# Recommendation tower: pairs in one chunk and two, layer 2 inside the next interactions, and an eleventh table looked up late

**Trace summary.** One profiled execution on the slowest core, in us unless ns is written; L12 is line 12 of the kernel. 1 busy time (PEld: TensorE's weight loads), 2 busy tenths in 40 slices (PEclk: granted clock), 3 DMA queues, 4 the chain that ended last, 5 costly groups with the idle time before them and its releaser, 6 DMA issues.

```text
span 111.8 us, 3486 instructions
## 1 busy us (share of the span) xinstructions
PE 93.9 (84%) x1491; PEld 76.1 (68%) x1491; DVE 60.0 (54%) x145; ACT 59.0 (53%) x111; POOL 70.3 (63%) x72
## 2 busy tenths in 40 slices
PE   0569997999999999999777699888987589947792
PEld 0225884775878888888556698678975469936790
DVE  5559929979799999995025321352213252115111
ACT  5099899499999999996302313023410051402121
POOL 3777868777788787777777677767776750000000
DMA  2996899999936796446221112211221120000000
GB/s 56 292 251 157 206 262 307 228 243 230 208 92 205 228 272 148 120 121 171 64 75 53 53 47 67 56 53 47 66 57 51 48 66 10 0 6 6 0 6 1
DMA packets 6643, 12.94 MB, mean 116 GB/s; under 512 B 2840, under 2 KB 3362, under 8 KB 6628
## 3 DMA queue, kind: packets, MB, share of 16 engines
q1 hardware_dynamic: 4579, 8.52, 28.9%
q0 software_dynamic: 2048, 4.20, 14.8%
HBM read 12.70 MB, written 0.01 MB: 114 GB/s over the span
## 4 chain that ended last, share of the span: by engine, by line
PE 65%; DVE 12%; issue 10%; ACT 7%; DMA 3%; SPq 1%; DVEq 0%; ACTq 0%
PE g_bank L341 11%; PE h_both L371 11%; PE g_bank L304 10%; PE g_bank L309 9%; PE h_both L304 5%; PE h_both L309 5%; DVE hot L461 5%; PE x_bank L325 4%; ACT table_hi L537 3%; PE m_bank L382 3%; DMA table<-in_tbl 3%; PE t_bank L382 3%; DVE z_wide L479 3%; DVE table_lo L465 2%; ACT zt L591 2%
## 5 line engine op out<-in xcount | busy, mean ns | idle before, releaser
L266 POOL DMA_INDIRECT rows<-in_tbl,ids_sb x64 | 69.5, 1085 | 20.3 <-issue 18.9
L461 DVE TENSOR_SCALAR hot<-ids_wide,row_of 125x512 fp32r<-125x512 f16 x64 | 27.3, 482 | 4.1 <-ACT ids_wide L564 4.0
L341 PE MATMUL g_bank<-xt 128*27 128x26 f32 x1024 | 13.3, 192 | 6.5 <-issue 5.4
L341 PEld LDWEIGHTS g_bank<-xt 128*27 128x27 f32 x1024 | 11.2, 104 | 9.1 <-issue 8.2
L304 PE MATMUL g_bank<-hot,table_hi 125*128 125x512 f32 x44 | 14.5, 460 | 1.2 <-DVE hot L461 1.0
L465 DVE TENSOR_TENSOR table_lo<-table,table_hi 125x512 fp32r<-125x512 f32 (+1 forms) x20 | 14.5, 723 | 1.4 <-ACT table_hi L537 1.3
L545 ACT ACTIVATE distance<-ids_wide,row_of 125x512 f32<-125x512 f16 x22 | 14.7, 724 | 0.1
L434 ACT COPY z<-z_wide 128x78 f32<-128x78 f32 (+3 forms) x16 | 2.8, 242 | 22.6 <-DVE z_wide L479 22.6
L537 ACT CAST table_hi<-table 125x1024 fp32r<-125x1024 f32 (+1 forms) x10 | 11.3, 1126 | 3.1 <-DMA table<-in_tbl 3.1
L304 PEld LDWEIGHTS g_bank<-hot,table_hi 125*128 125x128 f32 x44 | 8.8, 208 | 5.9 <-DVE hot L461 1.8
L371 PE MATMUL h_both<-zt,w_pairs 128*128 128x128 f32 x96 | 11.8, 279 | 1.0 <-ACT zt L591 0.6
(11 more groups left out here) (52 smaller groups left out, 78.4 us busy)
## 6 DMA issues: line engine op xcount, KB each, us to landing
table<-in_tbl SPq DMA_DIRECT2D x7, 448.0 KB
table<-in_tbl SPq DMA_DIRECT2D x3, 560.0 KB
rows<-in_tbl,ids_sb POOLq DMA_INDIRECT x64, 4.7
ids_wide<-ids_by_table SPq DMA_DIRECT2D x1, 640.0 KB, 9.6
w<-in_W_top SPq DMA_DIRECT2D x1, 512.0 KB
table<-in_tbl SPq DMA_DIRECT2D x7, 52.0 KB
ids_wide<-ids_by_table SPq DMA_DIRECT2D x1, 256.0 KB, 4.7
dense_sb<-in_r_dense_features SPq DMA_DIRECT2D x1, 256.0 KB, 5.8
```

Source lines behind the costliest of these rows:

```text
L266: pool.indirect_dma_start(rows[:, t % RB, place_of[s], :], None, tables[s - 1], bass.IndirectOffsetOnAxis(ids_sb[:, t, s - 1:s], 0),).then ...
L341: mm = pe.matmul(gram[S * j:S * j + F, :, half, i], xt[:, s, 0:F], xt[:, s, 0:M], start=True, stop=True)
L461: nc.vector.tensor_scalar(hot[:, q, c, :], ids_wide[0:TR, i, :], row_of[:, c:c + 1], None, ALU.is_equal).then_inc(hot_ready_v, 1)
```

**Timings so far.**

- time, median of 3: 115.56 us (113.84 to 116.12)
- the profiled execution: 113.73 us, span 111.8 us
- TensorE busy: 93.9 us (84%)
- VectorE, ScalarE busy: 60.0 us, 59.0 us
- GpSimd busy: 70.3 us, last gather issued at 90.5 us
- granted TensorE clock: 1.00 of full speed in all stretches
- lookups; interactions of the first tile: 7.5 to 54.2 us; from 54.9 us

**Task.**

```python
e = stack([tbl_f[ids[:, f]] for f in range(26)], axis=1)       # tables of 1000, 1250, 12500 or 125000 rows
combined = concatenate([dense[:, None, :], e], axis=1)         # 512 x 27 x 128
inter = einsum('bfd,bgd->bfg', combined, combined)
z = concatenate([dense, inter[:, iu, ju]], axis=1)             # the 351 pairs above the diagonal
h = concatenate([z, dense], axis=1)
h = maximum(h @ W_top1 + b_top1, 0)                            # 607 -> 512
h = maximum(h @ W_top2 + b_top2, 0)                            # 512 -> 256
y = h @ W_top3                                                 # 256 -> 1
```

**Patch.** Table 1 (1,250 rows) is looked up too, for tiles 1 to 3 only; tile 0 still gathers it. Its marks are all VectorE's, and its products come between the halves of tile 0's interactions. The pairs are packed in nine bundles instead of eight, the first two of which fill a first chunk of 128 that is turned, copied and multiplied apart from the other two chunks. Layer 2 of a tile goes between the halves of the next tile's interactions, and layer 3 into the second half. In the lookups, VectorE widens the first table's ids, ScalarE one table ahead; the dense features are turned in between the first table's products and placed in `xt` in the same copy as the first table; small filling products run on TensorE while it waits for the ids.

```diff
-    small = [0, 3, 4, 5, 6, 15, 16, 19, 20, 25]
+    small = [0, 3, 4, 5, 6, 15, 16, 19, 20, 25, 1]
-    by_vector = [6, 6, 7, 7, 8, 6, 6, 6, 6, 6]
+    by_vector = [7, 6, 7, 7, 8, 6, 6, 6, 6, 6, 10]
+    LATE = K - 1
-    bundles = [(0, 3), (3, 6), (6, 9), (9, 12), (12, 16), (16, 19), (19, 22), (22, 26)]
-    CUT = 12
+    bundles = [(0, 3), (3, 5), (5, 8), (8, 11), (11, 14), (14, 17), (17, 20), (20, 23), (23, 26)]
+    FIRST = 2
+    CUTS = [(0, 5), (5, 14), (14, 26)]
...
+    def group_of(t, g):
+        return [s for s in groups[g] if t == 0 or s != small[LATE] + 1]
...
+            def fill(n):
+                for _ in range(n):
+                    pe.matmul(h_bank[1][0:F, 0:2], ident[:, 0:F], ident[:, 0:2], start=True, stop=True)
             def spread_ids():
                 pe.wait_ge(consts_ready, 3)
+                fill(28)
...
+                fill(8)
...
             def look_up(i, q):
...
+                if i == LATE:
+                    bank, samples = h_bank[1][:, 0:B - P], slice(P, B)
...
+                    if i == 0 and 1 <= c <= NT:
+                        turn_dense(c - 1)
...
             def interact(t):
...
                     for i in range(16):
+                        if half == 1 and i == 8 and t > 0:
+                            layer3(t - 1)
...
-                        if t > 0:
-                            layer3(t - 1)
-                        turn_next(t, 0)
+                        turn_next(t, 0)
+                        if t < NT - 2:
+                            turn_next(t, 1)
+                        if t == 0:
+                            look_up(LATE, LATE % 2)
+                        if t > 0:
+                            layer2(t - 1, 0)
+                            layer2(t - 1, 1)
...
                 layer1_dense(t)
-                turn_next(t, 1)
-                turn_pairs(t)
-                turn_next(t, 2)
-                layer1_pairs(t)
-                turn_next(t, 3)
-                layer2(t, 0)
-                layer2(t, 1)
+                turn_first_pairs(t)
+                turn_next(t, 2 if t < NT - 2 else 1)
+                layer1_first(t, 0)
+                turn_other_pairs(t)
+                layer1_first(t, 1)
+                turn_next(t, 3 if t < NT - 2 else 2)
+                layer1_others(t)
+                if t == NT - 2:
+                    turn_next(t, 3)
+            layer2(NT - 1, 0)
+            layer2(NT - 1, 1)
             layer3(NT - 1)
...
+            dve.wait_ge(ids_spread, 1)
+            nc.vector.tensor_copy(ids_wide[0:TR, 0, :], spread_bank[0][0:TR, 0:B]).then_inc(first_ids_ready, 1)
...
+            def keep_turned(t):
+                dve.wait_ge(zt_rest_turned, t + 1)
+                nc.vector.tensor_copy(zt[:, 1:ZC, :], zt_rest.rearrange("p (k s) -> p k s", k=ZC - 1),
+                                      ).then_inc(zt_rest_copied, 1)
...
-                if i < SPREAD:
-                    widen(i)
+                if i + 1 < SPREAD:
+                    widen(i + 1)
...
+                if j == 0:
+                    act.wait_ge(dense_turned, NT)
+                    first, n = 0, 2
...
+            def place_late():
+                act.wait_ge(small_summed, K)
+                nc.scalar.copy(xt[:, P:B, small[LATE] + 1], h_bank[1][:, 0:B - P]).then_inc(small_placed, 1)
...
             def pack_pairs(t):
-                act.wait_ge(z_ready, 2 * t + 1)
+                act.wait_ge(z_ready, len(CUTS) * t + 1)
+                for k in range(FIRST):
+                    op = pack(nc.scalar.copy, k)
+                op.then_inc(z_first_packed, 1)
...
+                act.wait_ge(zt_first_turned, t + 1)
+                nc.scalar.copy(zt[:, 0, :], zt_first).then_inc(zt_first_copied, 1)
...
-                if i == 2:
-                    act.wait_ge(dense_kept, 1)
-                    nc.scalar.copy(xt[:, :, 0], x_bank[0][:]).then_inc(dense_placed, 1)
```

More of the change, by code:

```diff
@@ L31, in dlrm_tower @@
     SPREAD = 3
-    REPEATS = [(3, 5), (5, 10)]
+    REPEATS = [(3, 5), (5, 11)]
     TR = 125
     TB = 4
-    small = [0, 3, 4, 5, 6, 15, 16, 19, 20, 25]
+    small = [0, 3, 4, 5, 6, 15, 16, 19, 20, 25, 1]
     K = len(small)
@@ L47, in dlrm_tower @@
     assert all(tables[f].shape[0] == TR * tc for f, tc in zip(small, tc_of))
-    gathered_f = [f for f in range(T) if f not in small]
+    gathered_f = [f for f in range(T) if f not in small[:LATE]]
     groups = [[8, 9, 10, 11], [12, 13, 14, 15], [22, 23, 24, 25], [2, 3, 18, 19]]
@@ L58, in dlrm_tower, with rows_until @@
             place_of[s] = len(place_of)
+    def group_of(t, g):
+        return [s for s in groups[g] if t == 0 or s != small[LATE] + 1]
+    def rows_until(t, g):
+        return sum(len(group_of(u, g)) for u in range(t % RB, t + 1, RB))
     def runs(group):
@@ L67, in runs @@
         return found
-    bundles = [(0, 3), (3, 6), (6, 9), (9, 12), (12, 16), (16, 19), (19, 22), (22, 26)]
-    CUT = 12
-    bundle_at = [sum((b - a) * (M - a) for a, b in bundles[:k]) for k in range(len(bundles) + 1)]
-    ZC = (bundle_at[-1] + P - 1) // P
+    bundles = [(0, 3), (3, 5), (5, 8), (8, 11), (11, 14), (14, 17), (17, 20), (20, 23), (23, 26)]
+    FIRST = 2
+    CUTS = [(0, 5), (5, 14), (14, 26)]
+    widths = [(b - a) * (M - a) for a, b in bundles]
+    bundle_at = [sum(widths[:k]) if k < FIRST else P + sum(widths[FIRST:k]) for k in range(len(bundles) + 1)]
+    FIRST_END = sum(widths[:FIRST])
+    ZC = 3
+    assert FIRST_END <= P and P < bundle_at[-1] <= ZC * P
     def pair_start(f):
@@ L134, in h1_out @@
             return h_bank[c % 2][:, c // 2 * P:c // 2 * P + P]
+        zt_first = t_bank[:, 0:P]
+        zt_rest = m_bank[:, P:3 * P]
         h2_out = [m_bank[:, 0:P], t_bank[:, 3 * P:4 * P]]
@@ L147, in dlrm_tower @@
         ids_spread = sem("ids_spread")
+        first_ids_ready = sem("first_ids_ready")
         ids_wide_ready = sem("ids_wide_ready")
@@ L173, in dlrm_tower @@
         z_ready = sem("z_ready")
+        z_first_packed = sem("z_first_packed")
         z_packed = [sem("z_packed_v"), sem("z_packed_s")]
-        zt_turned = sem("zt_turned")
-        zt_copied = sem("zt_copied")
+        zt_first_turned = sem("zt_first_turned")
+        zt_first_copied = sem("zt_first_copied")
+        zt_rest_turned = sem("zt_rest_turned")
+        zt_rest_copied = sem("zt_rest_copied")
         h1_summed = [sem("h1_summed0"), sem("h1_summed1")]
@@ L185, in wait_for_ids @@
         def wait_for_ids(eng, i):
-            if i < SPREAD:
-                eng.wait_ge(ids_wide_ready, i + 1)
+            if i == 0:
+                eng.wait_ge(first_ids_ready, 1)
+            elif i < SPREAD:
+                eng.wait_ge(ids_wide_ready, i)
             else:
@@ L219, in _ @@
             load_table(0)
+            sp.dma_start(dense_sb[:], dense.rearrange("(p t) d -> p t d", p=P)).then_inc(dense_loaded, 16)
             load_table(1)
@@ L225, in _ @@
             repeat_ids(0)
-            sp.dma_start(dense_sb[:], dense.rearrange("(p t) d -> p t d", p=P)).then_inc(dense_loaded, 16)
             load_table(3)
@@ L264, in _ @@
                 for g in range(NX):
-                    for s in groups[g]:
+                    for s in group_of(t, g):
                         pool.indirect_dma_start(
@@ L283, in spread_ids, with turn_dense @@
                               stop=True).then_inc(ids_spread, 1)
-            def turn_dense():
+            def turn_dense(t):
                 pe.wait_ge(dense_loaded, 16)
-                for t in range(NT):
-                    mm = pe.transpose(x_bank[0][:, t * P:t * P + P], dense_sb[:, t, :], ident[:])
-                mm.then_inc(dense_turned, 1)
+                pe.transpose(g_bank[:, t * P:t * P + P], dense_sb[:, t, :], ident[:]).then_inc(dense_turned, 1)
             def look_up(i, q):
                 pe.wait_ge(hi_ready, i + 1)
[L293 to L298, removed]
+                if i == LATE:
+                    bank, samples = h_bank[1][:, 0:B - P], slice(P, B)
+                else:
+                    j = two_of[i]
+                    if j >= 2:
+                        pe.wait_ge(small_placed, j - 1)
+                    at = 512 if i == 0 else (i - twos[j][0]) * 512
+                    bank, samples = small_bank[j % 2][:, at:at + 512], slice(0, B)
                 for c in range(tc_of[i]):
@@ L314, in turn_group @@
                 n = NX * t + g
-                pe.wait_ge(gathered[t % RB][g], 16 * len(groups[g]) * (t // RB + 1))
+                pe.wait_ge(gathered[t % RB][g], 16 * rows_until(t, g))
                 if n >= 2:
                     pe.wait_ge(x_placed[n % 2], n // 2)
-                elif n == 0:
-                    pe.wait_ge(dense_placed, 1)
                 elif n == 1:
-                    pe.wait_ge(ids_wide_ready, SPREAD)
-                for k, s in enumerate(groups[g]):
+                    pe.wait_ge(ids_wide_ready, SPREAD - 1)
+                for k, s in enumerate(group_of(t, g)):
```

(125 more changed lines are left out.)

11 lines of the change are left out of this document (4 added, 7 removed).

**Outcome.** The kernel now needs 4.0% less time.

| | before | after |
|---|---|---|
| time, median | 114.73 us (4 runs, 113.84 to 116.12) | 109.00 us (4 runs, 108.50 to 109.69) |
| ratio to before | | 0.960, 95% interval 0.955 to 0.966 |
| profiled execution, its span | 113.73 us, 111.8 us | 109.69 us, 107.6 us |
| TensorE busy | 93.9 us (84%) | 99.5 us (92%) |
| GpSimd busy | 70.3 us | 69.9 us |

The account below looks back on a forecast made before the run. The prediction took ScalarE and VectorE to set the pace until about 30 us and TensorE's work, not the gathers, to count later. Late table +3.1, tiles -3.6, lookups -2.8 gave -3.3 us: 115.56 to 112.3 us, between 109.8 and 115.3.

Parts of the forecast that it names:

- the late table: Eleventh table's 20 products between the first tile's halves: 3.4 us of unhidden TensorE work, less 0.3 for transposes, net +3.1 us.
- nothing hanging on the gathers: GpSimd's stream: three gathers saved end it earlier, but nothing in the chain of waits hangs on it.
- the 6.4 us of gain forecast for everything else: Forecast gains outside the late table: tiles -3.6 us and lookups -2.8 us.
- Moving layer 2 saves nothing by itself: Tiles: layer 2 moves between the halves of the interactions, but by itself saves nothing.
- only as a risk: Interactions: unexplained issue gaps growing by one per tile, with transfer-bound lookups gaining nothing, would give near 118 us; slower: 0.09.
- The lookups: Start of the kernel: ScalarE's and VectorE's savings mostly reach the interactions, -2.8 us.
- The merged dense copy: Lookups: ScalarE's 1.22 us copy of dense features disappears into the first table's copy, which already takes 1.20.
- the vanished wait of VectorE: Lookups: VectorE's 2.08 us wait for the third widened ids falls away, since ScalarE widens one table ahead.
- The first marks start half a microsecond sooner: Lookups: the first marks were to start half a microsecond sooner.
- The tiles: Last tile: about 1 us of layer 1 goes behind packing and the copy shrinks, about 1.4 us off; all tiles -3.6.
- the 0.6 us forecast for each of the second and third tile: Earlier tiles: TensorE already turns gathered rows in the packing gap and idles only some 0.6 us.
- the 1 us of the first tile: First tile, gap during packing: TensorE has 1 us of idle time to lose.

**Why the forecast of a gain held, and most of its reasons did not.**

**The main cause.** In the profiled executions the span fell by 4.2 us (111.8 to 107.6), by TensorE's own program: six pauses gone (6.65 us), the interactions of the first tile 1.88 us earlier, 0.72 us less in the last tile, against 3.68 us for the late table and 2.04 us of new waits for gathered rows (1.28) and their placing (0.76). That gives 3.5 us; most of the rest is three turns fewer (0.11 us each) and smaller waits for pairs. And none of it counts unless GpSimd's gathers keep up, since the last tile's interactions need the last of them. With only the eleventh table undone, so with three gathers more, the kernel took 114.81 us, 0.999 of before (0.994 to 1.005). With the eleventh table alone in the kernel before it took 115.07 us, 1.004 (0.998 to 1.009): TensorE ended that kernel and got 3.68 us more work, about as much as the pauses shrank by. Both together gave 109.0 us, 0.960 (0.955 to 0.966). The starts of the last tile's interactions show it too: 96.86 us before, 96.57 without the late table, 97.08 with it alone, 92.97 with all.

**The late table was priced as a pure cost of 3.1 us, with nothing hanging on the gathers; that was the step that failed.** Its TensorE price was right: 3.4 us were estimated, 3.68 measured. But that nothing hangs on the gathers was read from the chain of the kernel before. The last gather there was issued at 90.48 us; with the 2.47 us that the last one takes to land in the kernel after, its rows were there at about 93.0 (an estimate), and TensorE turned them at 94.64: a margin of about 1.6 us, smaller than the 6.4 us of gain forecast for everything else. The rest of the change also delayed the gathers, by about 2.4 us at the 61st in the row (86.73 to 89.15 us). Most likely the vanished idle time of VectorE did it: the two gathers over that idle time took 1.00 and 0.94 us, and in the same stretch of the kernel after, with VectorE busy 5.96 of 6 us, 1.35 to 1.89; no run tested it alone. With the rest of the change and 64 gathers, the last landed at 95.06 us in place of 91.62, and TensorE waited four times for gathered rows, 7.2 us in all. Those waits have a second price: in that run, after TensorE was busy 0.66 us in a stretch of 2, the granted clock was 0.70 and then 0.50, 1.2 GHz in place of 2.4, and four products took 1.15 us in place of 0.64. The Trainium skill, "TensorE: Matmul & The Clock Gate", section "What's actually happening", has TensorE fall to 1.2 GHz when it idles; here the trace agrees, though a wait of 2.21 us at 79 to 81 us in the same run left the clock at 1.00.

**Occupancy hid the gathers.** GpSimd was busy 63% of the span before and 65% after, while TensorE stood at 84% and 92%, and yet GpSimd's stream ends the chain after. From its first gather at 2.76 us to the end of the last at 90.09 it was busy 69.0 us and counted as idle for 18.3, in 60 pieces of 0.30 with nothing awaited; the 17.5 us behind it, without a gather, lower the share further, and the rows need 2.47 us more to land. The Trainium skill, "Perfetto Trace Analysis", section "Identifying the Most-Contended Engine", takes the occupancy percentage of GpSimd as a fair measure of how close it is to its limit; here it isn't, by the 62% of the chain that its gathers hold.

**"Moving layer 2 saves nothing by itself" was wrong in the trace, and by little in the time.** The kernel before had six pauses of TensorE with no named cause, in its runs of small interactions or right behind one, 6.65 us in all; the kernel after has none. With layer 2 put back, three came again, 3.71 us, and the ratio was 0.965 (0.956 to 0.973). With layers 2 and 3 moved alone in the kernel before, the pauses fell to 3.56 us; there the time was 0.988 (0.978 to 0.997), because a new wait of 0.88 us for placed rows at the start of each of three tiles took 2.65 us back. The forecast had counted these pauses only as a risk.

**What the pauses are.** The traces point to the supply of instructions. Beside the data, they list transfers that bring instructions, of 16,384 bytes each: twelve in the kernel before, and one in its stretch from 82.0 to 83.4 us, just before the pause that ends at 84.68.

```profile
q8 instruction: 12, 0.20, 0.7%
...
q8 instruction: 1, 0.02, 5.8%
```

Each of the six pauses ends 1.3 to 1.6 us after the end of such a transfer:

| transfer ends, us | 56.81 | 60.69 | 71.56 | 83.34 | 87.18 | 98.92 |
|---|---|---|---|---|---|---|
| pause ends, us | 58.18 | 62.25 | 72.92 | 84.68 | 88.50 | 100.42 |

All 22 such pauses in the eight traces end 1.2 to 1.6 us after one. They also lie at fixed distances in the program: between two pauses of the kernel before stand 253, 507, 505, 255 and 505 of TensorE's products and weight loads, each close to a multiple of 254, and twelve blocks of 254 are about all that its program has (2,982). So the pauses fit a TensorE that has used up one block of instructions before the next is ready: 64 small products with their weight loads go by in about a microsecond, 128 such instructions, while 24 products of layer 1 with theirs, 48 instructions, take 2.94. This also fits what the work between the halves doesn't explain: with the late table alone, 40 more products and weight loads stand in the first tile, the block ends fall elsewhere in the second and third tile, and their pauses shrank from 3.08 to 0.50 us with nothing changed between their halves. With layer 2 moved alone, one pause lay inside layer 2's products, again 1.2 us behind a transfer. No run changed the supply of instructions by itself, so this is read from times and places, not from an experiment.

**The lookups were over-sized:** 2.8 us forecast, 1.88 measured (interactions begin at 52.98 in place of 54.86 us). The merged dense copy and the vanished wait of VectorE came as said. "The first marks start half a microsecond sooner" failed: they began at 7.67 us, later than the 6.91 of before, as the filling products held up the turning of the ids. Without these products the marks began at 6.65 and the interactions at 51.67 us; whether the kernel as a whole gains by it, the times leave open (0.953, 0.948 to 0.957).

**The tiles were over-sized:** 1.4 us forecast in the last tile, 0.72 measured (5.79 to 5.07 us from VectorE's first transpose to layer 1's end). The remaining path still runs through a copy and two turns, which now queue behind the first chunk's products. Of the 0.6 us forecast for each of the second and third tile, the waits that the trace names for the pairs gave about 0.1 (0.29 us before, 0.17 and 0.18 after), and the 1 us of the first tile is a pause of 1.31 us that belongs to the six.

**Why the sum held all the same.** The forecast was 3.3 us, and the spans gave 4.2. The terms for the lookups and the last tile were too large by 0.9 and 0.7 us, those for the other tiles by about 2, the first tile's 1 us being part of the pauses; the late table was 0.3 us too cheap. The forecast left out 6.65 us of pauses on one side and, on the other, about 2 us of waits at the end of tile 2. With these corrections the sum would be 4.0 us. That the errors nearly cancel is luck: the direction was right, and the size came from terms that the forecast did not have.

**What to carry to other kernels.**

Before pricing work that takes load off a second engine, compare when that engine's last product is ready with when the bounding engine takes it, and hold the margin against the gain forecast for everything else; a margin smaller than the gain means that the other stream will set the end. A change with two halves that each relieve one stream is worth testing as four kernels, since each half alone can measure as nothing. And unnamed pauses belong in the sum as a term, not in the risks; where they stand in a long run of very short instructions, compare their ends with the transfers of instructions that the trace lists.

**What was not expected of the hardware.**

TensorE paused for 0.6 to 1.6 us at six places among 1,024 small products (80 of them in 1.26 us otherwise) with no semaphore awaited: 6.65 us before, 0 after, 3.71 with layer 2 back, 2.56 with the late table alone. Every one of the 22 pauses of this kind ended 1.2 to 1.6 us after a transfer of 16,384 bytes of instructions had ended.

A wait of 2.69 us for gathered rows was followed, in one execution, by a granted clock of 0.50, and so was one of 2.17 us in the run with the eleventh table undone, while the kernel after, with a wait of 1.28 us there, kept 1.00.

With the new order of the lookups, the stream of gathers ran late: the thirteenth began at 22.39 us in place of 20.11, though GpSimd's own gathers up to there were the same. The gathers were long where VectorE was busy without a break (1.35 to 1.89 us from 14 to 20 us) and 0.94 to 1.00 over its idle time; whether VectorE is the cause, no run tested.
